# Eight chained transformer blocks on two lanes: scale and shift at the copies, score banks used twice, tokens added on another engine

**Profiler page.** One profiled execution on the slowest core, in us unless ns is written; L12 is line 12 of the kernel. 1 busy time (PEld: TensorE's weight loads), 2 busy tenths in 40 slices (PEclk: granted clock), 3 DMA queues, 4 the chain that ended last, 5 costly groups with the idle time before them and its releaser, 6 DMA issues.

```text
span 195.7 us, 4497 instructions; the slowest of 8 cores (186.1 to 195.7 us)
## 1 busy us (share of the span) xinstructions
PE 171.6 (88%) x1639; PEld 125.5 (64%) x1640; DVE 115.5 (59%) x338; ACT 56.7 (29%) x143; POOL 60.1 (31%) x89
## 2 busy tenths in 40 slices
PE   8639799899969999998997789986689989999994
PEld 3407476676748889666765447744555865559793
DVE  4035155698535785576677887689676784853500
ACT  2200274111606000104234115531254214156150
POOL 3002200415202539709923576438001122010100
PEclk9966999999969999999999966999999999999999
DMA  4489999999984000000000000000000000000000
GB/s 127 155 278 311 310 291 303 286 322 301 302 353 192 11 0 3 3 0 0 3 0 0 3 0 0 5 0 0 3 0 3 0 0 5 3 0 0 0 30 27
DMA packets 4884, 17.78 MB, mean 91 GB/s; under 512 B 896, under 2 KB 2176, under 8 KB 3712
## 3 DMA queue, kind: packets, MB, share of 16 engines
q1 hardware_dynamic: 4576, 16.98, 26.7%
q10 hardware_dynamic: 288, 0.52, 0.9%
HBM read 17.24 MB, written 0.26 MB: 89 GB/s over the span
## 4 chain that ended last, share of the span: by engine, by line
PE 54%; DMA 13%; SPq 10%; DVE 10%; issue 7%; POOL 3%; ACT 2%; POOLq 0%; DVEq 0%
PE bank L633 13%; DMA weight<-in_fside 13%; PE bank L641 11%; PE bank L628 9%; PE bank L698 5%; PE bank L720 5%; PE bank L733 4%; SPq L478 3%; PE bank L802 3%; DVE x_hat L999 2%; DVE neg_max L930 2%; PE bank L688 2%; PE bank L713 2%; SPq L471 2%; SPq L476 1%
## 5 line engine op out<-in xcount | busy, mean ns | idle before, releaser
L930 DVE TENSOR_REDUCE neg_max<-bank 128x4 f32<-128x512 f32 x40 | 24.9, 684 | 18.0 <-PE bank L698 18.0
L856 ACT ACTIVATE probs<-bank 128x512 f32<-128x512 f32 x40 | 21.4, 601 | 40.1 <-PE bank L720 32.0
L542 POOL TENSOR_TENSOR root<-var_eps,halves 128x1 f32<-128x1 f32 x16 | 8.9, 554 | 70.1 <-DVE var_eps L966 29.6
L641 PE MATMUL bank<-x_t,weights_A 128*128 128x128 f32 x128 | 18.8, 288 | 2.7 <-ACT x_t L826 2.3
L641 PEld LDWEIGHTS bank<-x_t,weights_A 128*128 128x128 f32 x128 | 16.3, 195 | 5.7 <-issue 3.2
L698 PE MATMUL bank<-k_eo_A,q_t 32*128 32x256 f32 x192 | 15.4, 440 | 0.9 <-ACT q_t L844 0.5
L733 PE MATMUL bank<-probs,v_one_A 128*32 128x128 f32 x384 | 14.7, 278 | 0.8 <-ACT probs L856 0.6
L641 PE MATMUL bank<-x_t,weights_F 128*128 128x128 f32 x128 | 15.1, 276 | 0.0
L641 PEld LDWEIGHTS bank<-x_t,weights_F 128*128 128x128 f32 x128 | 14.9, 192 | 0.3 <-issue 0.2
L633 PE MATMUL bank<-weights_F,probs 128*128 128x256 f32 x64 | 15.0, 382 | 0.0
L826 ACT COPY x_t<-bank 128x128 f32<-128x128 f32 x19 | 4.5, 269 | 34.0 <-PE bank L628 34.0
(11 more groups left out here) (117 smaller groups left out, 279.4 us busy)
## 6 DMA issues: line engine op xcount, KB each, us to landing
weights_F<-in_weights_F SPq DMA_DIRECT2D x2, 2052.0 KB, 19.9
weights_A<-in_weights_A SPq DMA_DIRECT2D x4, 1026.0 KB, 18.2
weight<-in_fside SPq DMA_DIRECT2D x2, 1024.0 KB, 24.3
rows_A<-in_rows_A SPq DMA_DIRECT2D x3, 512.0 KB, 25.5
weights_A<-in_weights_A SPq DMA_DIRECT2D x1, 1024.0 KB, 11.1
rows_F<-in_rows_F SPq DMA_DIRECT2D x2, 384.0 KB, 24.2
rows_A<-in_rows_A SPq DMA_DIRECT2D x1, 768.0 KB, 24.5
weights_A<-in_weights_A ACTq DMA_DIRECT2D x2, 256.0 KB, 5.2
```

The source lines that it names most:

```text
L542: nc.gpsimd.tensor_tensor(root[x][:], var_eps[x][:], power, ALU.pow).then_inc(done["pool", "root"], 1)
L641: mm = nc.tensor.matmul(dst[:, 128 * f:128 * f + 128], w[:, c, 128 * f:128 * f + 128], tokens_t[:, c, :], start=(c == 0), stop=(c == KC - 1))
L856: nc.scalar.activation(dst, scores(x, s, j)[:], ACT.Exp).then_inc(done["act", "exp"], 1)
L930: nc.vector.tensor_reduce(group_max(x, j), src, AX_X, ALU.max, negate=True).then_inc(done["dve", "max"], 1)
```

**Starting point.**

- three runs: 195.68, 194.44, 195.21 us; median 195.21
- profiled execution: 197.49 us, its slowest core spans 195.7
- spans of the eight cores: 186.1 to 195.7 us
- busy on the slowest core: TensorE 171.6, weight loads 125.5, VectorE 115.5, ScalarE 56.7, GpSimd 60.1 us
- loads: 17.8 MB; the DMA engines are about full from 10 to 58 us and empty after 63

**Task.**

```
A0  self attention, causal + key mask     x = x + attn(x)            LN0
A1  cross attention to ctx, key mask      x = LN0 + attn(LN0, ctx)   LN1
F0  relu feed-forward 256-1024-256        x = LN1 + ffn(LN1)         LN2
A2  cross attention, pair mask, biases    x = LN2 + attn + b_o       LN3
A3  cross attention, scores * weight, drop mask, biases              LN4, then LN5
A4  cross attention, no mask, biases      x = LN4 + attn(LN5, ctx)   LN6
A5  self attention, shared mask, biases   x = x + attn(LN6)          LN7
F1  gelu feed-forward                     x = x + ffn(LN7)
```

**Change tried.** Six things change.

- Gamma and beta are applied where the transposed tokens are copied (`x_t`): there a feature lies on a partition, so they are one number per partition, in columns of `weights_<stage>`. `x_hat` becomes one VectorE instruction, `(x - mean) * r`; `centre` goes, but for LN4. The residual needs gamma and beta too, so GpSimd now makes `res = x_hat * gamma + (beta + b_o)` in two instructions, the rows of beta and b_o joined once (`join`).
- The value bias is added at `o_t` (the weights of a softmax sum to 1), per partition.
- `R` stays in A2 and A4 alone. In A0, A1, F0, A3, A5 and F1 the first `O` or `Y` opens the bank and VectorE adds the tokens (`sum`, for F1 `last`) into `x_sum` in SBUF, from which `stats` and `x_hat` read. The flag that turns a row into NaN is added there too.
- `mT` goes into score bank 0 and the outputs of `PV` into score banks 0 and 1, where they had banks of their own. Of the transposed masks in A0, A2 and A5, three of four banks are written by a new beat `MT` ahead of the maxima's reading, the fourth at `ST`, which now waits for both halves of `q_max`.
- `k_eo` of stages with biases may run on ScalarE, as four instructions (VectorE needs two).
- All five tables are new. `rows_A4` shrinks from 768 to 384 KB, `rows_A5` from 512 to 128, `rows_F1` from 384 to 128, `rows_A2` and `rows_A3` from 512 to 384.

```diff
-1.PV.A0.1 1.PV.A0.3 0.K.A1:3 0.mT.A0:0 0.V.A0:7 1.oT.A0.1:1 1.oT.A0.0:3 0.ST.A0 1.nT.A0.0:0 1.R.A0:3 1.nT.A0.1:1
...
+1.PV.A0.0 1.PV.A0.3 1.PV.A0.1 0.mT.A0 0.MT.A0 1.oT.A0.1:3 1.oT.A0.0:1 0.ST.A0 1.nT.A0.0:2 1.nT.A0.1:4 1.O.A0.0:3
...
+TOKENS_ON_PE = {s for s in STAGES if f"0.R.{s}:" in TENSOR}
...
             if kind in ("M", "S"):
-                return [made(x, "exp", s, place)]
-            if kind == "R":
+                return [made(x, "o_raw", s, place)] if place < 2 else [made(x, "exp", s, place)]
+            if kind in ("R", "O", "Y"):
                 return sum_taken(x, s)
...
+        def maxima_t(x, s):
+            return scores(x, s, 0)
+        def outputs_t(x, s, j):
+            return scores(x, s, j // 2)
...
+                    n = INPUT_LN[s]
+                    pool.wait_ge(*made(x, "x_hat", n))
+                    nc.gpsimd.tensor_tensor(res[x][:], x_hat[x][:], row(s, LN[n]["g"]), ALU.mult).then_inc(scaled[x], 1)
+                    pool.wait_ge(scaled[x], STAGES.index(s))
+                    if residual_bias(s):
+                        pool.wait_ge(*made(0, "join", s))
+                    nc.gpsimd.tensor_tensor(res[x][:], res[x][:], row(s, LN[n]["b"]), ALU.add).then_inc(done["pool", "res"], 1)
...
                     for odd in range(2):
                         pe.wait_ge(*made(x, "q_max", s, odd))
+                    full = s in MASKED_TWICE
+                    if full:
+                        masks_t(x, s, range(1))
...
+                    elif kind == "MT":
+                        for j in range(1, GROUPS):
+                            pe.wait_ge(*made(x, "max", s, j))
+                        masks_t(x, s, range(1, GROUPS)).then_inc(done["pe", "MT"], 1)
...
+                            act.wait_ge(stage_loaded[s], all_loaded(s))
+                            nc.scalar.activation(x_t[x][:, c, :], src, ACT.Identity, scale=gamma[s][:, c:c + 1], bias=beta[s][:, c:c + 1]
+                                                 ).then_inc(done["act", "x_t"], 1)
...
+                            nc.scalar.activation(o_t[x][:, c, :], src, ACT.Identity, bias=b_v[s][:, c:c + 1]).then_inc(done["act", "o_t"], 1)
...
+                        ins = nc.vector.tensor_scalar(x_hat[x][:], src, mean_var[x][:, 0:1], by[:, 0:1], ALU.subtract, ALU.mult)
+                    ins.then_inc(done["dve", "x_hat"], 1)
...
+                        if s in ATTN and ATTN[s]["nan"]:
+                            dve.wait_ge(*made(x, "flag", s))
+                            ins = nc.vector.scalar_tensor_tensor(out=x_sum[x][:], in0=total(x, s), scalar=nan_flag[x][:, 0:1],
+                                                                 in1=tokens_of(x, s)[:], op0=ALU.add, op1=ALU.add)
+                        else:
+                            ins = nc.vector.tensor_tensor(x_sum[x][:], total(x, s), tokens_of(x, s)[:], ALU.add)
+                        ins.then_inc(done["dve", kind], 1)
```

More of the change, by code:

```diff
@@ new lines @@
+0.Y.F1.1
+"""
+VECTOR = """
+1.x_t.A0.0 0.q_t.A0.0 0.keys.all 1.mask.self 1.k_eo.A0 1.q_t.A0.1 1.max.A0.0 1.max.A0.1 1.max.A0.2 1.max.A0.3 0.v.A0
+0.mask.self 1.q_max.A0.0 1.q_max.A0.1 0.max.A0.3 0.max.A0.2 0.max.A0.0 0.max.A0.1 1.o_raw.A0.1 0.q_max.A0.0
+0.q_max.A0.1 1.norm.A0.1 1.norm.A0.0 1.o_t.A0.1 1.sum.A0 1.stats.LN0 0.o_raw.A0.1 0.norm.A0.0 1.x_hat.LN0 0.norm.A0.1
+1.x_t.A1.0 0.k_eo.A1 0.sum.A0 0.stats.LN0 0.x_hat.LN0 1.max.A1.0 1.max.A1.2 1.max.A1.1 1.max.A1.3 0.q_t.A1.0
+0.q_t.A1.1 1.q_max.A1.1 1.q_max.A1.0 0.max.A1.3 0.max.A1.0 0.max.A1.2 0.max.A1.1 0.q_max.A1.1 0.q_max.A1.0
@@ new lines @@
+0.join.F0 1.res.A1 0.res.A1 0.bias.A3 0.join.A3 0.k_one.A2 0.drop.A3.0 1.k_one.A2 1.root.LN1 0.flag.A1 0.bias.A4
+0.root.LN1 1.res.F0 1.drop.A3.0 1.side.A3.0 1.drop.A3.1 1.root.LN2 1.side.A3.1 0.res.F0 0.bias.A5 0.root.LN2
+0.drop.A3.1 0.res.A2 0.drop.A3.3 0.side.A3.1 1.res.A2 1.drop.A3.2 1.drop.A3.3 1.side.A3.3 0.drop.A3.2 0.side.A3.0
+0.side.A3.2 0.k_one.A4 1.root.LN3 1.side.A3.2 0.root.LN3 0.side.A3.3 0.res.A3 1.less.A3.0 1.less.A3.2 1.less.A3.1
+1.less.A3.3 1.flag.A3 0.less.A3.1 1.res.A3 0.less.A3.0 0.less.A3.3 1.root.LN4 0.flag.A3 1.root.LN5 0.root.LN4 1.res.A4
@@ L38 @@
+0.root.LN5 0.res.A4 1.k_one.A4 1.root.LN6 0.root.LN6 1.k_one.A5 0.flag.A5 1.flag.A5 0.k_one.A5 1.root.LN7 0.res.F1
+0.root.LN7 1.res.F1
+"""
+SYNC = """
+1.store.out 0.store.out
+"""
 ATTN = {
@@ L171 @@
-1.side.A3.1 0.k_one.A2 0.drop.A3.3 0.res.A2 1.side.A3.0 1.root.LN3 1.k_one.A4 0.root.LN3 1.res.A3 0.side.A3.2 0.res.A3
-1.less.A3.0 1.less.A3.2 1.less.A3.1 0.side.A3.3 0.less.A3.0 0.less.A3.1 0.less.A3.2 1.flag.A3 0.less.A3.3 1.root.LN4
-1.root.LN5 0.flag.A3 0.k_one.A4 0.root.LN4 0.bias.A5 0.res.A4 0.root.LN5 1.res.A4 1.root.LN6 0.root.LN6 1.flag.A5
-1.k_one.A5 0.k_one.A5 0.flag.A5 1.root.LN7 0.root.LN7
-"""
-SYNC = """
-1.store.out 0.store.out
-"""
 def beats(table):
```

366 lines of the change are left out of this document (195 added, 171 removed).

**Effect.** The edit saved 6.0% of the run time.

Timed in turn with the kernel before, the changed kernel takes 0.940 of its time, 95% interval 0.930 to 0.950; the profiled run is 183.4 us, where 185.6 was forecast with a range of 181.0 to 191.0. Repeated with more rounds (`e1_after_again`) it is 0.932 [0.927, 0.937], 183.0 us beside 195.6. (In some executions all cores of one die had a lower clock, among them two of the changed kernel's first three, 196.5 and 198.3 us; ratios and means are of fast runs alone.) The number came out. Most of the steps behind it did not.

A forecast was written before the change was run, and what follows sets the result against it. The slowest core bounds the time, by TensorE's work plus waits for loads and slow clocks. Terms sum to -9.6 us, so 187.9 profiled; less the 2.3 by which the median lies lower, 185.6 us, range 181.0 to 191.0.

The forecast's parts named there:

- Token matmuls, -4.7: TensorE: twelve of sixteen `R` go at 0.43 us each, 5.2 us less 0.5 kept back as filling.
- Lane 0's masks, -1.1: A0: the 1.27 us wait for a bank holding the maxima goes, with 0.2 of it left.
- A4's load, -3.1: Value projection of A4: 1.69 us wait for its load goes, and 1.4 us of slow clock behind it.
- `k_one`, -0.45: A1: GpSimd runs it ahead of the drops, so TensorE's 0.45 us wait goes.
- no wait from 50 to 62 us on any core: Sign for the new profile: no wait in that interval on any core, with full clock there.
- Gaps at A3 and A4, -1.5: TensorE waits at A3 and A4, 4.5 us in all, shrink by a third in the new order.
- The slow clock at A3, -1.4: A3 on core 0: slow clock cost 2.8 us; half goes as the waits before it shorten.
- Copies, +1.2: Copies with scale and shift: 0.1 to 0.2 us longer each, at some six places where TensorE waits.
- Sums, +1.0: VectorE sums ahead of ten layer norms: 3.4 us of chain, two thirds hidden by TensorE's other lane; bounds 0 and 5.6.
- below 3: Sign for the new profile: TensorE's waits for `x_hat` stay below 3 us.
- `x_hat` at 0.48 us or less: Sign for the new profile: VectorE's `x_hat` takes at most 0.48 us when GpSimd is quiet.
- a slow clock of 5 us or more in another stage of the slowest core: Sign that the forecast is wrong, if the new profile's slowest core shows one.

The follow-up runs named there:

- e1_after_again: The changed kernel itself, unaltered, timed again with more rounds: 183.0 us, ratio 0.932 to the kernel before.
- e7: Kernel before, with twelve of its sixteen token matmuls left out and nothing in their place: ratio 1.000 to the kernel before, 0.3 us less on the mean core.
- e2: Changed kernel with ten token matmuls back in place of ten VectorE sums: ratio 0.960 to the kernel before, 4.9 us slower than the change on the mean core.
- e10: Changed kernel without eight VectorE sums (A0, A1, F0, A3), nothing in their place: ratio 0.938 to the kernel before, 0.4 us below the change on the mean core.
- e4: Changed kernel, next group taking all four banks waits until the other lane's maxima are read: ratio 0.951 to the kernel before, 3.9 us slower than the change.
- e3: Changed kernel with all four transposed masks written behind the maxima: ratio 0.945 to the kernel before, 3.5 us slower than the change on the mean core.
- e6: Kernel before, with lane 1's value projection of A4 moved later, behind K of A2: ratio 1.002 to the kernel before, 0.0 us on the mean core.
- e5: Changed kernel with x_t and o_t copied without scale, shift or bias: ratio 0.932 to the kernel before, 1.7 us below the change on the mean core.
- e9: Changed kernel with token matmuls back for sums, masks behind maxima, and four-bank groups waiting for maxima, together: ratio 0.996 to the kernel before, 12.1 us slower than the change.

**Why the prediction was right, and where it was not.**

The time, the sign and the range held. Of the steps, few did.

- **Token matmuls, -4.7: failed as worked out.** The step took the duration of a row of the old order and kept 0.5 of 5.2 back as filling. Nearly all of it was filling there (e7: 0.3 us, with an error of 0.3). It is worth about 3.7 for ten in the new order, which leaves fewer holes (e2 less e10).
- **Lane 0's masks, -1.1: far too small.** One wait of the old trace was priced; the free bank allows an order worth 3.9 (e4), and the early masks, which the prediction names only as filling inside this term, 3.5 (e3).
- **A4's load, -3.1, and `k_one`, -0.45: failed as separate terms.** The beat that waited for the load filled another wait, which came out when it went (e6). `k_one` alone was not tried. No core of the new profile waits for A4's `V`. But core 6 stands still for 1.04 us at 55.60, in the middle of `K`, against "no wait from 50 to 62 us on any core".
- **Gaps at A3 and A4, -1.5: failed.** LN3's wait fell from 0.98 to 0.17 us, but the 1.39 us ahead of LN5's transposes stayed 1.38, and from LN3 to LN6 the quiet core gained nothing (42.3 us, then 42.7).
- **The slow clock at A3, -1.4: too small.** It is gone on all four cores that had it; that at A4, of which the sum has nothing, stayed. On core 0 LN3 to LN6 fell from 45.1 to 42.8 us.
- **Copies, +1.2: right in sign, a little small** (e5, 1.7 with an error of 0.4 on the mean core).
- **Sums, +1.0: within its bounds, near the lower** (e10, 0.4 net for eight, with an error of 0.5). TensorE waits 1.6 us for `x_hat` in all, "below 3" as announced.
- **`x_hat` at 0.48 us or less: from SBUF yes (0.40), from a bank no (0.54).** By the Trainium skill's "VectorE: DVE Perf Modes", section "The perf-mode tier table", the estimate from SBUF was 0.35; the measurement, 0.40, decides.
- **Missing:** the start (about 1.3), and the wait for `ctx_t`, which the last paragraph of the prediction names as a sign of being wrong (a slow clock of 5 us or more in another stage of the slowest core). It cost that core more than 3.5 us, and was outweighed.

So 9.6 us were foretold, and 12.5 measured on the slowest core (e1) and 11.5 on the mean one. That they lie so near is luck, since errors cancel: terms for waits that would have come back in the old order, against reorderings whose worth could not be seen in it. The three undone parts sum to 12.1 (e9); the copies and `ctx_t` stand against them, the start with them.

What stays open: how the start's 1.3 us and the pair of A4's load and `k_one` share in the total, since e9 keeps them and is no faster than the original; it also has the waits for `res`, 1.6 us, and the dearer copies, 1.7, which the original had not. Nor does e4 tell the free bank from the order made for it.

**What to carry to other kernels.**

An instruction's price is its duration only if the order has no hole beside it: take it out of the old program, in place, before pricing it, and look whether the idle time rises by as much as the busy time falls. A freed buffer is worth the order that it permits and not the wait that is seen. And where one engine runs slack work, place it behind the other engine's chain instruction and not beside it.
